# One-hots of an edge-count matrix: from one scalar compare per tile to one two-tensor compare per batch

## What was changed

Strips have 16 destinations instead of 32 and four tiles of 160 columns instead of six of 320; two strips share a PSUM bank and one copy by ScalarE. Both keys and low indices are kept as f16, each written twice side by side, and one compare of two tensors makes all eight one-hots of a pair of strips, or eight low tiles. The key goes through the table products as two f16 parts. 24 low tiles are written before the wait for the table; two pairs before the branch. ScalarE's centring is gone: the squares take the mean as a bias, and VectorE centres and scales each row tile (`make_xs`) ahead of the split.

```diff
-    W = 32
-    NW = NP // W
-    U = 6
+    W = 16
+    PAIR = 2 * W
+    NV = NP // W
+    NW = NP // PAIR
+    U = 4
     SETS = 4
+    BATCH = 8
...
-    SPREAD = 512
+    SPREAD = 256
     HW = NT * W
-    LEAD, PACE = 24, 4
+    LEAD = 24
...
-        slots = at("slots", 51200, [P, SETS, U, HW], F16)
+        slots = at("slots", 51200, [P, SETS, 2 * U, HW], F16)
+        xs_f = at("xs_f", 61440, [P, 2, D])
...
-        kw = at("kw", 72000, [P, NW * U])
+        kw = at("kw", 68416, [P, NV * U, 2], F16)
...
# ScalarE
-            def centre(t):
-                s.activation(x_in[:, t, :], x_in[:, t, :], ACT.Identity, bias=ln_neg[:, t:t + 1]).then_inc(ln_centred, 1)
-
             def square(t):
-                act.wait_ge(ln_centred, t + 1)
                 if t >= 2:
                     act.wait_ge(ln_squared, t - 1)
-                s.activation(junk[:, t % 2, :], x_in[:, t, :], ACT.Square, accum_out=ln_sq[:, t:t + 1]).then_inc(ln_squared, 1)
+                s.activation(junk[:, t % 2, :], x_in[:, t, :], ACT.Square, bias=ln_neg[:, t:t + 1],
+                             accum_out=ln_sq[:, t:t + 1]).then_inc(ln_squared, 1)
 
             def round_xs(t):
-                q = next(q for q, (a, b) in enumerate(CHUNK_TILES) if a <= t < b)
-                act.wait_ge(scl_ready, q + 1)
-                s.activation(xs_r[:, t, :], x_in[:, t, :], ACT.Copy, scale=scl[:, t:t + 1]).then_inc(xs_round, 1)
+                act.wait_ge(xs_made, t + 1)
+                s.activation(xs_r[:, t, :], xs_f[:, t % 2, :], ACT.Copy).then_inc(xs_round, 1)
...
                 for w in range(NW):
                     act.wait_ge(c_built, w + 1)
-                    s.activation(CTr[:, :, windows_of(w)], ps[:, 4 + w % 2, 0:HW].rearrange("p (a n) -> p a n", a=NT),
+                    s.activation(CTr[:, :, w * PAIR:(w + 1) * PAIR].rearrange("p a (b n) -> p b a n", b=2),
+                                 ps[:, 4 + w % 2, 0:2 * HW].rearrange("p (b a n) -> p b a n", b=2, a=NT),
                                  ACT.Copy).then_inc(ct_done, 1)
                     if w < NT - EARLY:
                         add_row(w + EARLY)
                     elif w == NT - EARLY:
                         negate()
-                        centre(0)
-                    elif w < NT - EARLY + 2 * NT:
-                        i = w - (NT - EARLY)
-                        (square if i % 2 else centre)(i // 2)
-                    elif w >= NW - EARLY:
-                        round_xs(w - (NW - EARLY))
-
-            for t in range(EARLY, NT):
+                    elif w <= 2 * NT - EARLY:
+                        square(w - (NT - EARLY + 1))
+
+            for t in range(NT):
                 round_xs(t)
# VectorE
+            twice = lambda pairs, n: pairs.unsqueeze(2).broadcast_to([P, pairs.shape[1], n // 2, 2])
+
+            def low_tiles(begin, end):
+                for j in range(begin, min(end, ET), BATCH):
+                    V.tensor_tensor(oh_lo[:, j:j + BATCH, :].rearrange("p j (n o) -> p j n o", o=2),
+                                    iota_h[:, 0:P].rearrange("p (n o) -> p n o", o=2).unsqueeze(1).broadcast_to([P, BATCH, P // 2, 2]),
+                                    twice(lo_c[:, j:j + BATCH, :], P), ALU.is_equal)
+
+            def one_hots(into, keys):
+                n = 2 * U if keys.shape[1] == 2 * U else U
+                return V.tensor_tensor(into.rearrange("p j (n o) -> p j n o", o=2),
+                                       iota_h[:, :].rearrange("p (n o) -> p n o", o=2).unsqueeze(1).broadcast_to([P, n, HW // 2, 2]),
+                                       twice(keys, HW), ALU.is_equal)
+
+            def pair_one_hots(w):
+                one_hots(slots[:, w % SETS, :, :], kw[:, w * 2 * U:(w + 1) * 2 * U, :]).then_inc(oh_ready, 1)
...
+            low_tiles(0, LEAD)
 
             v.wait_ge(selected, 1)
...
+            for w in range(AHEAD):
+                pair_one_hots(w)
             v.wait_ge(table_ready, 2)
...
+            def make_xs(t):
+                q = next(q for q, (a, b) in enumerate(CHUNK_TILES) if a <= t < b)
+                v.wait_ge(scl_ready, q + 1)
+                if t >= 2:
+                    v.wait_ge(xs_ready, t - 1)
+                V.tensor_scalar(xs_f[:, t % 2, :], x_in[:, t, :], ln_neg[:, t:t + 1], scl[:, t:t + 1], ALU.add,
+                                ALU.mult).then_inc(xs_made, 1)
+
             def split_xs(t):
                 v.wait_ge(xs_round, t + 1)
-                V.scalar_tensor_tensor(xs_l[:, t, :], x_in[:, t, :], scl[:, t:t + 1], xs_r[:, t, :].bitcast(F32), ALU.mult,
-                                       ALU.subtract).then_inc(xs_ready, 1)
+                V.tensor_tensor(xs_l[:, t, :], xs_f[:, t % 2, :], xs_r[:, t, :].bitcast(F32), ALU.subtract).then_inc(xs_ready, 1)
 
             with v.If(is_uneven == 0):
-                for w in range(NW):
-                    low_tiles(LEAD + (w - 1) * PACE if w else 0, LEAD + w * PACE)
+                for w in range(AHEAD, NW):
+                    if w % 2 == 0:
+                        low_tiles(LEAD + (w // 2 - 1) * BATCH, LEAD + w // 2 * BATCH)
                     if w >= SETS:
                         v.wait_ge(c_built, w - SETS + 1)
-                    for i in range(U):
-                        last = V.tensor_scalar(slots[:, w % SETS, i, :], iota_h[:, :], kw[:, w * U + i:w * U + i + 1], None,
-                                               ALU.is_equal)
-                    last.then_inc(oh_ready, 1)
+                    pair_one_hots(w)
...
# TensorE
             for q in range(2):
-                T.matmul(ps[:, 2, 0:NW * U], key_f[:, q, :], sel[:, q, :, :].rearrange("p w i -> p (w i)"), start=q == 0, stop=q == 1)
+                last = T.matmul(ps[0:1, 3, 0:NV], jcol_h[:, q:q + 1], sel[:, q, :, 0], start=q == 0, stop=q == 1)
             for q in range(2):
-                last = T.matmul(ps[0:1, 3, 0:NW], jcol[:, q:q + 1], sel[:, q, :, 0], start=q == 0, stop=q == 1)
+                for key in (key_hi, key_lo):
+                    last = T.matmul(ps[:, 2, 0:NV * U], key[:, q, :], sel[:, q, :, :].rearrange("p w i -> p (w i)"),
+                                    start=q == 0 and key is key_hi, stop=q == 1 and key is key_lo)
             last.then_inc(selected, 1)
...
-                    into = ps[:, 4 + w % 2, 0:HW]
-                    hi, lo = divmod(w * W, P)
+                    into = ps[:, 4 + w % 2, 0:2 * HW].rearrange("p (b m) -> p b m", b=2)
                     pe.wait_ge(oh_ready, w + 1)
-                    for i in range(U):
-                        T.matmul(into, oh_lo[:, bass.ds(firsts[w % FETCH] + i, 1), :].rearrange("p o n -> p (o n)"),
-                                        slots[:, w % SETS, i, :], start=i == 0, stop=False)
-                    T.matmul(into[:, hi * W:(hi + 1) * W], ident_h[:, :], ident_h[:, lo:lo + W],
+                    for b in range(2):
+                        for i in range(U):
+                            T.matmul(into[:, b, :], oh_lo[:, bass.ds(firsts[(2 * w + b) % FETCH] + i, 1), :].rearrange("p o n -> p (o n)"),
+                                     slots[:, w % SETS, b * U + i, :], start=b == 0 and i == 0, stop=False)
+                    hi, lo = divmod(w * PAIR, P)
+                    T.matmul(into[:, :, hi * W:(hi + 1) * W], ident_h[:, :], ident_h[:, lo:lo + PAIR].rearrange("p (b n) -> p b n", b=2),
                              start=False, stop=True).then_inc(c_built, 1)
```

More of the change, by code:

```diff
@@ L50, in gnn_moe_kernel @@
     EREST = NE - (NE // P) * P
-    W = 32
-    NW = NP // W
-    U = 6
+    W = 16
[3 more added lines that the diff above has]
+    U = 4
     SETS = 4
-    EC = ET + U
-    MAXG = EC // U
-    SPREAD = 512
+    BATCH = 8
+    EC = -(-(ET + U) // U) * U
+    MAXG = -(-ET // U)
+    SPREAD = 256
     HW = NT * W
-    LEAD, PACE = 24, 4
-    WHOLE = -(-(ET - LEAD) // PACE)
+    LEAD = 24
+    WHOLE = -(-(ET - LEAD) // BATCH)
     FAR = 64.0
@@ L73, in gnn_moe_kernel @@
     assert NT == 10 and KT == 4 and MT == 8 and 0 < EB <= P and NE > 3 * P
-    assert MAXG * U >= ET and HW < SPREAD and P % W == 0 and U * P + 1 < 4096 and WHOLE < NW and NW % FETCH == 0
+    assert MAXG * U >= ET and HW < SPREAD and P % PAIR == 0 and 4 * WHOLE < NV and NV % FETCH == 0 and EC >= -(-ET // BATCH) * BATCH
     xn_rows = nc.dram_tensor("xn_rows", [N, D], F32).ap()
@@ L96, in gnn_moe_kernel @@
         CTr = at("CTr", 0, [P, NT, NP], F32R)
-        slots = at("slots", 51200, [P, SETS, U, HW], F16)
-        iota_h = at("iota_h", 66560, [P, HW], F16)
-        woff = at("woff", 67200, [P, NW * U])
-        sel = at("sel", 68160, [P, 2, NW, U])
-        kw = at("kw", 72000, [P, NW * U])
[L102 to L118, removed]
+        slots = at("slots", 51200, [P, SETS, 2 * U, HW], F16)
+        xs_f = at("xs_f", 61440, [P, 2, D])
+        iota_h = at("iota_h", 65536, [P, HW], F16)
+        woff = at("woff", 65856, [P, NV, U])
+        sel = at("sel", 67136, [P, 2, NV, U], F16)
```

(160 more changed lines are left out.)

23 lines of the change are left out of this document (5 added, 18 removed).

## The computation

```python
def _gcn_conv(x, W, b, src, dst, norm, n):
    msgs = x[src] * norm[:, None]
    agg = jax.ops.segment_sum(msgs, dst, num_segments=n)
    return agg @ W + b
deg = jax.ops.segment_sum(jnp.ones_like(src), dst, num_segments=n)
dinv = jnp.where(deg > 0, jax.lax.rsqrt(deg), 0.0)
norm = dinv[src] * dinv[dst]
z = relu(_gcn_conv(layernorm(x), W1, b1, src, dst, norm, n))
z = _gcn_conv(z, W2, b2, src, dst, norm, n)       # then normalised in groups of 64
x = x + z
x = x + moe(layernorm(x), wg, w0, w1, wo)         # top 2 of 16 experts
```

## The kernel as it stood

| what | value |
|---|---|
| time, median of 3 runs | 947.84 us (944.73 to 949.84) |
| profiled execution: its time, its span | 947.51 us, 945.7 us |
| 20 to 40 us: PE busy, DVE busy, ACT busy, granted clock | 9.85, 18.42, 8.13 us; 0.99 |
| 40 to 60 us | 14.98, 20.00, 10.24 us; 0.76 |
| 60 to 80 us | 15.45, 19.96, 8.47 us; 0.76 |
| 80 to 98 us | 15.07, 18.00, 6.16 us; 0.89 |
| 98 to 118 us | 20.00, 8.37, 5.69 us; 1.00 |

### Profiler output for the unedited kernel

How to read it: one execution, slowest core, us unless ns; L and a number is a source line. 1 busy time by engine, 2 the same in 40 slices (tenths; PEclk the granted TensorE clock), 3 DMA queues, 4 the chain that set the end, 5 groups by cost and what they waited for, 6 DMA issues and landing times.

```text
span 945.7 us, 17208 instructions
## 1 busy us (share of the span) xinstructions
PE 841.9 (89%) x6323; PEld 688.4 (73%) x6340; DVE 652.3 (69%) x1267; ACT 423.3 (45%) x604; POOL 154.3 (16%) x154
## 2 busy tenths in 40 slices
PE   1668998999999999996388999999999999999990
PEld 0445887777777777785277788888899888898870
DVE  7999446665566666777868887666776666766653
ACT  1552322433443444113247776555575555664510
POOL 2001101000000000331202222222220222211434
PEclk9987999999999999996589999999999999999995
DMA  7300020001111100532079998778677778677237
GB/s 238 126 1 1 2 89 1 33 12 44 44 44 44 44 0 0 201 102 94 28 281 386 326 324 279 263 255 296 233 244 246 249 253 279 222 242 246 67 95 236
DMA packets 76580, 145.95 MB, mean 154 GB/s; under 512 B 6352, under 2 KB 10780, under 8 KB 76548
## 3 DMA queue, kind: packets, MB, share of 16 engines
q1 hardware_dynamic: 68404, 125.28, 38.8%
q0 software_dynamic: 4048, 12.92, 4.4%
q10 hardware_dynamic: 4096, 7.34, 2.1%
HBM read 127.56 MB, written 17.97 MB: 154 GB/s over the span
## 4 chain that ended last, share of the span: by engine, by line
PE 73%; DVE 16%; issue 4%; DMA 2%; ACT 2%; POOL 1%; ACTq 0%; SPq 0%; DVEq 0%; POOLq 0%
PE ps L1456 10%; PE ps L1343 7%; PE ps L1463 7%; PE ps L1461 7%; PE ps L1332 7%; PE ps L1478 5%; PE ps L1479 5%; DVE slots L849 5%; PE ps L1482 5%; PE ps L1251 5%; PE ps L1389 4%; PE ps L1329 4%; PE ps L1346 3%; DVE oh_lo L797 3%; DVE w_l L1021 1%
## 5 line engine op out<-in xcount | busy, mean ns | idle before, releaser
L1021 DVE TENSOR_TENSOR w_l<-raw,w_r 128x2048 bf16<-128x2048 f32 x96 | 217.8, 2283 | 11.7 <-ACT w_r L658 11.6
L658 ACT ACTIVATE w_r<-raw 128x2048 fp32r<-128x2048 f32 x96 | 181.3, 1907 | 8.7 <-DMA raw<-in_L_ffn_wo 8.7
L1456 PE MATMUL ps<-xT_r,w_r 128*128 128x224 f32 x1024 | 148.3, 288 | 10.9 <-DVE h_f L1145 6.8
L1461 PE MATMUL ps<-xT_l,w_r 128*128 128x0 bf16 x1024 | 156.1, 232 | 0.0
L1463 PE MATMUL ps<-xT_r,w_l 128*128 128x0 bf16 x1024 | 154.8, 233 | 0.0
L1456 PEld LDWEIGHTS ps<-xT_r,w_r 128*128 128x128 f32 x1024 | 127.2, 194 | 10.2 <-DVE h_f L1145 7.4
L1478 PE MATMUL ps<-w_r,hT_r 128*128 128x512 f32 x232 | 101.4, 437 | 1.8 <-DVE hT_l L1151 1.7
L1461 PEld LDWEIGHTS ps<-xT_l,w_r 128*128 128x128 bf16 x1024 | 96.9, 98 | 3.1
L1463 PEld LDWEIGHTS ps<-xT_r,w_l 128*128 128x128 bf16 x1024 | 97.9, 97 | 0.1
L1145 DVE TENSOR_TENSOR h_f<-ps,sil 128x448 f32<-128x448 f32 x64 | 39.9, 623 | 83.4 <-PE ps L1463 76.8
L1479 PE MATMUL ps<-w_r,hT_l 128*128 128x512 f32 x232 | 91.2, 393 | 0.0
(11 more groups left out here) (264 smaller groups left out, 1473.9 us busy)
## 6 DMA issues: line engine op xcount, KB each, us to landing
raw<-in_L_ffn_w SPq DMA_DIRECT2D x64, 1024.0 KB, 7.0
raw<-in_L_ffn_wo SPq DMA_DIRECT2D x32, 1024.0 KB, 5.2
raw<-in_L_gnn_W SPq DMA_DIRECT2D x16, 512.0 KB, 3.7
y_rows<-zero_row SPq DMA_DIRECT2D x1, 5376.0 KB, 19.3
y_rows<-ysb ACTq DMA_DIRECT2D x16, 256.0 KB, 5.4
y_rows<-ysb ACTq DMA_DIRECT2D x16, 192.0 KB, 5.3
x_in<-in_x SPq DMA_DIRECT2D x1, 2304.0 KB
x_re<-in_x SPq DMA_DIRECT2D x9, 256.0 KB, 2.7
```

The source lines that it names most:

```text
L658: s.activation(w_r[:, m, half, :], raw[piece][:, :], ACT.Copy).then_inc(rounded[piece], 1)
L1021: V.tensor_tensor(w_l[:, m, half, :], raw[piece][:, :], w_r[:, m, half, :].bitcast(F32), ALU.subtract).then_inc(rested[piece], 1)
L1456: T.matmul(into(j), w_r[:, mat, half, lo:lo + P], xT_r[:, k, :], start=j == 0 and k == 0, stop=False)
L1461: T.matmul(into(j).shape_from_register(wide), w_top[:, mat, half, 2 * lo + 1:2 * (lo + P):2], xT_l[:, k, :].shape_from_register(wide), sta ...
```

## Measured

The edit cost 1.2% of the run time.

The change made the kernel 1.2% slower: 959.42 us (958.13 to 959.62, 4 runs) against 947.66 us (4 runs), a ratio of 1.0123 with a 95% interval of [1.0094, 1.0152]. The forecast was 915 us.

What follows compares the result with a forecast made beforehand. The prediction took VectorE's one-hot writing to bound the kernel until 98 us. Its terms, -32 (cheaper compares) + 5 (ScalarE bunching, degree hand-offs) + 2 (later split) - 8 (earlier start) = -33 us, gave 915 us, range 903 to 929.

Steps and rivals of the forecast that it cites:

- VectorE falls from 78 to 46 us: One-hot building on VectorE: 0.80 us per pair of strips, 0.66 us per batch of eight tiles; 32 us less.
- The rival: VectorE's two-tensor compare at f32 price: 1.42 us per pair, 81 us in all, about 951 us; slower overall given 0.03.
- TensorE needs 0.97 us for 6 x 320 columns, hence 0.65 us for 8 x 160, so it stays behind VectorE: Count-matrix products on TensorE, priced by columns: about 0.65 us per pair, close behind VectorE's 0.80 us.
- What the sum left out: The sum over build and split: -32 + 5 + 2 - 8 = -33 us, with no term for register reads or addresses.
- An earlier first pair and work moved ahead of the loop save 8 us: Ahead of the loop: three low batches under the table wait, half-width products and an earlier first pair save about 8 us.
- ScalarE's copies double in width and hold the first half: ScalarE in the build: copies go from 435 ns to perhaps 0.68 us, holding pairs to 1.5 us in the first half.
- The split of the scaled rows adds about 2 us: After the last copy: the chain make, round (715 ns), split begins later and adds about 2 us.
- The later stages move along: Stages after the build: they shift with it, so the summed -33 us carries through to the kernel's time.
- the main step: One-hot building on VectorE: batched 16-bit compares of two tensors cut 78 us to 46 us, 32 us less.
- the 5 us for ScalarE's copies and the hand-offs of the degrees: In the build: ScalarE's bunched work in the first half and the degree hand-offs give back some 5 us.

## Review

### Why the prediction was wrong

The main cause of the slower kernel: the build of the count matrix became bound by TensorE's instruction stream (reads of table entries into registers, and addresses worked out from registers), not by its products. With the first tile numbers written in as constants, so that neither stood in the stream, the changed kernel took 921.2 us instead of 959.4. With a single read and the addresses still from registers, it took 931.3 us. So the nine later reads cost 28 us: 23.8 us of gaps, and 3.8 us in the degree products (which sum the count matrix), whose granted clock was 0.50 to 0.61 beside the gaps and 1.00 without them. The other 10 us hold the addresses and a first product that came 5 us earlier; they are not parted further, because with constants a GpSimd operation of 8.5 us came onto the path.

- *VectorE falls from 78 to 46 us.* Right, and the saving was even a little larger: a pair of strips took 0.74 us where 0.80 was forecast, a batch of low tiles 0.60 us where 0.66 was; 40 x 0.74 + 21 x 0.60 = 42 us. The 16-bit compare of two tensors ran at about 0.55 ns per element (0.74 less 0.60 us over 256 elements). The rival, a compare at the price of a f32 operation on two tensors (1226 ns for 1024 elements, 1.2 ns each), did not happen. The Trainium skill, "VectorE: DVE Perf Modes" (section "Mode 2×_1P"), says that two tensors of 16 bits with adjacent, aligned elements go at two results per cycle; the doubled keys met that, and the trace agrees, with less than half of the f32 price per element.
- *TensorE needs 0.97 us for 6 x 320 columns, hence 0.65 us for 8 x 160, so it stays behind VectorE.* This is the step that failed. It priced TensorE by its columns alone and put the instructions between the products at nothing. Measured were 1.17 us a pair and, over four pairs, a gap of 2.86 us: about 1.9 us a pair, nearly three times the forecast and well above VectorE's 1.04 us (a pair's slots and half a batch of low tiles). The two terms that were missing are the next two points.
- *What the sum left out: the register reads.* This is the larger part. Twice as many strips need 80 table entries instead of 40, in ten reads instead of five. In mid-build a read stopped TensorE for 2.9 us, or for 1.9 us a little behind degree products. Before, VectorE was slow enough to hide them: with constants the kernel before gained only 3 us. From the first product at 29.7 us to the last copy at 109.3 us lie 79.7 us: 23.8 in the nine gaps, 9.5 in degree products, about 44 in the pairs. The Trainium skill, "Runtime: NRT & Kernel Launch" (section "Instruction fetch mechanics"), gives about 200 ns per register for register loads, in bulk too. Here, where the table lies in on-chip memory, the gaps come to 0.36 us per register, and likewise there is no saving in bulk: sixteen to a read made gaps of 5.8 us and 962.3 us in all.
- *What the sum left out: the addresses.* Strips of 16 halve the columns of a product but raise the products from 240 to 320, each with an address from a register. With a single read and a granted clock of 1.00, eight products still took 1.17 us; with constants the same eight took 0.56 us at full clock. So the price by columns was right for the array (the part that multiplies) at full clock and wrong for the stream. At the lower of the two clock levels the difference is small: at a granted clock of 0.50 (1.2 GHz), with constants, a pair took 1.07 us.
- *An earlier first pair and work moved ahead of the loop save 8 us.* VectorE did start its slots at 15.97 instead of 19.59 us, but TensorE's first product came at 29.7 us, later than the 27.0 us of before, and VectorE stood still from 20.7 to 31 us. Before, most of the late start was hidden behind VectorE's slower one-hots, which waited 2 us for it. Part of it is the transfer that zeroes `y_rows`: moved behind the row sums, it let the first product come at 24.2 us and the kernel take 955.3 us. With constants as well the first product came at 20.5 us; what held it for the 4 us since the table was ready stays open.
- *ScalarE's copies double in width and hold the first half.* Wrong: two strips of 16 are as wide as one of 32, a copy still took 437 ns, and ScalarE waited 63.5 us for TensorE.
- *The split of the scaled rows adds about 2 us.* Near the forecast: the aggregation began 1.3 us behind the last copy, after the 0.53 and 0.70 us of rounding and split.
- *The later stages move along.* Right: the aggregation began 11.2 us later than before, and the kernel took 11.8 us longer.

Tile numbers as constants and the zeroing transfer later, both together, gave 916.2 us, with VectorE bounding much of the build. So the main step holds, that one-hots are cheaper in batches and that this pays where TensorE can take the slots as they come: with constants in both kernels the change gained about 24 us (945.4 to 921.2). That 916.2 us lies so near the forecast is partly luck. It contains the gain from the later transfer and a wait for GpSimd's operation of 8.5 us, which the forecast did not have, and lacks the 5 us for ScalarE's copies and the hand-offs of the degrees that it did have. The lower granted clock of the changed kernel (0.82 and 0.76 from 40 to 80 us) went with the gaps: with a single read it was 1.00 in these stretches, and the pairs still took 1.17 us.

### What to carry to other kernels

An engine that waits may have a second limit just behind the first: its own instruction stream. Before halving the size of an operation, count what the stream holds per operation (addresses from registers, reads of registers) and compare the time that this takes with the new time of the engine that feeds it. Here 1.17 us per pair plus 2.9 us per four pairs, 1.9 us per pair, was as slow as the 1.92 us (1.27 + 0.65) that VectorE had needed for a strip and its four low tiles. An idle gap that the profile calls "issue" is looked up in the program: what stands there that no row shows? A gap that it puts down to another engine deserves the same look where that engine was done earlier: before the change TensorE stood idle 2.86 us ahead of its ninth strip, put down to VectorE, whose slots had been ready for 2.2 us. The price of a read stood there, hidden.

### What was not expected of the hardware

GpSimd's small power operation (`dinv`, 128x4) ran long in the two runs in which the changed kernel had its tile numbers as constants. Before (timeline of GpSimd):

```profile
75.39 1.05 POOL L471 TENSOR_TENSOR dinv<-deg,minus_half 128x4 f32<-128x4 f32 x1 [67.89 <-DVE deg L822]
```

After (timeline):

```profile
81.48 1.43 POOL L476 TENSOR_TENSOR dinv<-deg,minus_half 128x4 f32<-128x4 f32 x1 [73.96 <-DVE deg L834]
81.92 1.55 DVE L794 TENSOR_TENSOR slots<-iota_h,kw 128x1280 f16<-128x1280 f16 x2
```

With constants (timeline):

```profile
51.72 8.47 POOL L477 TENSOR_TENSOR dinv<-deg,minus_half 128x4 f32<-128x4 f32 x1 [44.33 <-DVE deg L835]
...
58.46 0.81 DVE L795 TENSOR_TENSOR slots<-iota_h,kw 128x1280 f16<-128x1280 f16 x1
...
60.24 2.07 PE L1261 MATMUL ps<-ident,dinv 128*128 128x128 f32 x8 [4.32 <-POOL dinv L477]
```

With constants it took 8.47 us and ended 0.9 us behind the last of VectorE's compares, which followed each other without a gap; the products that spread the result waited for it, 4.3 us. The Trainium skill, "SBUF — State Buffer" (section "Who interferes with whom"), says that a VectorE instruction with two inputs in SBUF contends with a GpSimd instruction that reads SBUF. The 8.47 us fit that. But after the change the same operation, beside the same compares, also without a gap, took only 1.43 us. So such compares alone do not explain the 8.47 us, and the cause stays open.
